# A two-layer block on one core: the first expert routing, done after attention for both batches at once, is split by batch and laid inside other stages

## The edit

The search and list are written for one batch at a time. Batch 0's goes inside batch 1's attention: two rounds in each of the 8 channel halves of the projection part (15 in all), the ties, slots, list and indices in slots 0 to 20 of the output part. Batch 1's goes inside the 16 expert runs of batch 0, two steps a run, so those runs are unrolled on TensorE, VectorE and ScalarE instead of looped. The list is packed in one burst of 32 matmuls instead of step by step. The second layer's modulation rows and columns move to the last slots of batch 0's output part, and expert 0's first weight matrix is split into high and low parts in batch 1's output part. The normalised tokens go to one DRAM tensor for each batch, so that the gather for batch 0 waits for batch 0 alone. The modulation of the gathered tokens moves from VectorE to ScalarE. The core of the diff (declarations, semaphore counts, the moved tie and slot steps, and most removed lines left out):

```diff
+            sp.wait_ge(row_step, 6 + 2 * B)
             load_w1(0)
             load_w2(0)
             sp.wait_ge(r_const, 5)
-            for b in range(B):
-                turn_lists(b)
+            for i in range(GB):
+                store_group(1, i, i % 2, 3 * GB + i + 1)
+                if i == 1:
+                    turn_lists(0)
+            store_prob(1)
+            for u in range(2):
+                sp.wait_ge(n_stored[u], 16 * (1 + G // 2))
+            sp.wait_ge(x_stored, 16 * (G + B))
...
-            next_weights(E, 0)
+            sp.wait_ge(w_lo_made, 4 * E - 2)
+            load_w1(0)
+            turn_lists(1)
+            sp.wait_ge(w_lo_made, 4 * E)
+            load_w2(0)
...
                 if q % (RUNS // B) == 0:
-                    pool.wait_ge(ids_made, 3 * (q // (RUNS // B)) + 3)
+                    b = q // (RUNS // B)
+                    pool.wait_ge(ids_made, 3 * b + 3)
+                    for u in range(2):
+                        pool.wait_ge(n_stored[u], 16 * (1 + GB // 2 * (b + 1)))
+                    pool.wait_ge(x_stored, 16 * (GB + 1) * (b + 1))
...
+            def number_rows(b, k):
+
+                act.wait_ge(c_hot, LS * b + k + 1)
+                if b:
+                    act.wait_ge(packed_ready, b)
+                for a in range(TP):
+                    t = TP * k + a
+                    nc.scalar.activation(hot_ci[:, k, a], hot_c[:, k % 2, a], ACT.Identity, scale=id_col[:, t:t + 1]).then_inc(ci_hot, 1)
...
+                    if b and 0 <= s - LIST_AT < LS:
+                        if s == LIST_AT:
+                            act.wait_ge(r_const, 3)
+                        number_rows(0, s - LIST_AT)
+                    if b and s in W1_AT:
+                        round_weights(0, 0, W1_AT.index(s))
...
+            def modulate_rows(q, u, b):
+
+                act.wait_ge(turned, q + 1)
+                for k in range(K):
+                    nc.scalar.activation(pT[:, k, 0:ROWS[u]], bank[k][:, 0:ROWS[u]], ACT.Identity, scale=mod_col[:, 0, 3, k, b:b + 1],
+                                         bias=mod_col[:, 0, 2, k, b:b + 1]).then_inc(pT_made, 1)
+
+            modulate_rows(0, 0, 0)
...
+                            if m == 3 and not (isinstance(q, int) and q == RUNS - 1):
+                                modulate_rows(q + 1, 1 - r, (q + 1) // (RUNS // B) if isinstance(q, int) else b)
+                            if not b and m in LIST_IN:
+                                for k in list_steps(2 * q + LIST_IN.index(m) - 1):
+                                    number_rows(1, k)
...
-            visits(0)
-            with act.Fori(1, VISITS // 2 - 1) as i:
-                visits(i)
-            visits(VISITS // 2 - 1)
+            for i in range(E // 2):
+                visits(i, 0)
+            with act.Fori(E // 2, E - 1) as i:
+                visits(i, 1)
...
+            def compare(b, r):
+
+                src = cand[:] if r else digit_i[:, 0]
+                for a in range(3):
+                    nc.vector.tensor_scalar(count_out[:, a], probT[:], src[:, a:a + 1].bitcast(f32), None, ALU.is_ge, ALU.add,
+                                            accum_out=count[:, a:a + 1]).then_inc(count_made, 1)
+
+            def open_search(b, from_bank):
+
+                dve.wait_ge(pt_ready, b + 1)
+                if b:
+                    dve.wait_ge(rt_ready, 2)
+                nc.vector.tensor_copy(probT[:], from_bank).then_inc(pt_made, 1)
+                nc.vector.memset(floor_i[:], 0).then_inc(pt_made, 1)
+                dve.wait_ge(pt_made, 2 * b + 2)
+                compare(b, 0)
+
+            def take_digit(b, r, from_bank):
+
+                dve.wait_ge(total_ready, SUMS * b + r + 1)
+                nc.vector.scalar_tensor_tensor(took[:], from_bank, float(CAP), digit_f[:, r], ALU.is_ge, ALU.mult).then_inc(took_made, 1)
+
+            def next_round(b, r):
+
+                n = ROUNDS * b + r
+                dve.wait_ge(took_made, n + 1)
+                nc.vector.tensor_tensor(took_xor[:, 0:1], took[:, 0:1], took[:, 1:2], ALU.bitwise_xor).then_inc(xor_made, 1)
+                nc.vector.tensor_tensor(took_xor[:, 1:2], took[:, 2:3], floor_i[:], ALU.bitwise_xor).then_inc(xor_made, 1)
+                dve.wait_ge(xor_made, 2 * n + 2)
+                nc.vector.tensor_tensor(floor_i[:], took_xor[:, 0:1], took_xor[:, 1:2], ALU.bitwise_xor).then_inc(cand_made, 1)
+                if r < ROUNDS - 1:
+                    dve.wait_ge(cand_made, 2 * n + 1 - b)
+                    nc.vector.tensor_tensor(cand[:], digit_i[:, r + 1], floor_i[:].to_broadcast([P, 3]), ALU.bitwise_xor).then_inc(cand_made, 1)
+                    dve.wait_ge(cand_made, 2 * n + 2 - b)
+                    compare(b, r + 1)
+                else:
+                    dve.wait_ge(cand_made, 2 * n + 1 - b)
+                    at = floor_i[:].bitcast(f32)
+                    nc.vector.tensor_scalar(above[:], probT[:], at, None, ALU.is_gt, ALU.add, accum_out=count[:, 0:1]).then_inc(count_made, 1)
+                    nc.vector.tensor_scalar(equal[:], probT[:], at, None, ALU.is_equal, ALU.add, accum_out=count[:, 1:2]).then_inc(count_made, 1)
+                    dve.wait_ge(count_made, COUNTS * b + 3 * ROUNDS + 2)
+                    nc.vector.tensor_tensor_scan(rank[:], ones[:], equal[:], 0.0, ALU.mult, ALU.add).then_inc(r_step, 1)
+
+            def pick_ties(b, at_floor):
+
+                n = 12 * b
...
+            def list_step(b, k):
+
+                n = LS * b + k
+                if n >= 2:
+                    dve.wait_ge(ci_hot, TP * (n - 1))
+                if b:
+                    dve.wait_ge(packed_ready, b)
+                over_experts(hot_c[:, k % 2], iota_c, CC, lo_tok, k).then_inc(c_hot, 1)
+                over_experts(hot_a[:, k], iota_a, AC, hi_tok, k).then_inc(a_hot, 1)
+
...
+                        h = 2 * (K * i + c)
+                        if b and h == 0:
+                            open_search(0, bank[0][:, 0:P])
+                        elif b:
+                            take_digit(0, h - 1, bank[0][:, 0:3])
+                            next_round(0, h - 1)
...
+                        if b:
+                            take_digit(0, h, bank[0][:, 0:3])
...
+                        if b:
+                            next_round(0, h)
...
+                    if b and s == 1:
+                        pick_ties(0, bank[0][:, 0:2])
+                    if b and s == 3:
+                        number_slots(0, bank[0][:, 0:1])
+                    if b and s == LIST_AT - 1:
+                        copy_slots(0, bank[0][:, 0:P], bank[1][:, 0:P])
+                        dve.wait_ge(r_const, 3)
+                    if b and 0 <= s - LIST_AT < LS:
+                        list_step(0, s - LIST_AT)
+                    if b and s == PACKED_AT:
+                        list_packed(0, bank[1][:, 0:8 * CC])
+                    if b and s == IDS_AT + 1:
+                        list_ids(0, bank[2][:, 0:PV * E])
+                    if b and s - 1 in W1_AT:
+                        split_weights(0, 0, (W1_AT.index(s - 1),))
...
-                    for k in range(K):
-                        nc.vector.tensor_scalar(pT[:, k, 0:n], bank[k][:, 0:n], mod_col[:, 0, 3, k, b:b + 1],
-                                                mod_col[:, 0, 2, k, b:b + 1], ALU.mult, ALU.add).then_inc(pT_made, 1)
...
+            def route(h):
+                if h < 0:
+                    return
+                if h == 0:
+                    open_search(1, bank[1][:, RF:RF + P])
+                elif h <= ROUNDS:
+                    take_digit(1, h - 1, bank[1][:, RF:RF + 3])
+                    next_round(1, h - 1)
+                elif h == 16:
+                    pick_ties(1, bank[1][:, RF:RF + 2])
+                elif h == 17:
+                    number_slots(1, bank[1][:, RF:RF + 1])
+                elif h == 18:
+                    copy_slots(1, bank[0][:, RF:RF + P], bank[1][:, RF:RF + P])
+                elif h == 25:
+                    list_packed(1, bank[1][:, RF:RF + 8 * CC])
+                elif h == 27:
+                    list_ids(1, bank[1][:, RF:RF + PV * E])
+                for k in list_steps(h):
+                    list_step(1, k)
 
...
+                            if not b and m in (0, 5):
+                                route(2 * q - (m == 0))
+                            if m in (2, 7) and more:
                                 split_weights(x + 1, 1 - v, (2 * r + m // 7,))
...
+            def sum_counts(b, r, to):
+                pe.wait_ge(count_made, COUNTS * b + 3 * (r + 1))
+                nc.tensor.matmul(to, same_e[:], count[:], start=True, stop=True).then_inc(total_ready, 1)
...
+            def pack_list(b, to):
+                pe.wait_ge(a_hot, LS * (b + 1))
+                pe.wait_ge(ci_hot, TB * (b + 1))
+                for g in range(2):
+                    for t in range(TB):
```

(219 more changed lines are left out.)

300 lines of the change are left out of this document (108 added, 192 removed).

## The program it belongs to

```python
qkv_out = jnp.einsum('bhnd,bhde->bhne', q, kv)          # kv is summed over all tokens of a batch
x = x + ga * ((qkv_out / (normalizer + 1e-08)) @ Wp + bp)
h = _layernorm(x, axis=-1) * (1 + cb) + sb
capacity = int(Sz * 2.0 / E) + 1                        # 513
scores = softmax(einsum('bsd,ed->bse', h, router_w))
gate_vals, sel_idx = top_k(scores.swapaxes(1, 2), capacity)   # each expert takes 513 tokens of each batch
h = gelu(einsum('becd,edh->bech', h[b_idx, sel_idx], w1) + b1)
y = einsum('bech,ehd->becd', h, w2) + b2
x = x + gb * zeros_like(x).at[b_idx, sel_idx].add(y * gate_vals[..., None])
```

## The kernel as it stood

| | |
|---|---|
| median of 3 executions | 1452.5 us (1451.54 to 1456.9) |
| the profiled execution, its own time | 1453.91 us |
| span of its trace | 1452.2 us |
| mean granted TensorE clock | 0.932 of full |
| PE busy | 1285.5 us (89%) |
| VectorE (DVE) busy | 868.1 us (60%) |
| ScalarE (ACT) busy | 635.7 us (44%) |

### Profiler output for the unedited kernel

The page is one execution under the profiler, slowest core; times in us unless marked ns, Lnnn a source line. Parts: engine busy times, 40 slices in busy tenths (PEclk is TensorE's granted clock), DMA queues, the critical chain, the costliest instruction groups (busy, mean ns, idle before and its releaser), DMA issues.

```text
span 1452.2 us, 24452 instructions
## 1 busy us (share of the span) xinstructions
PE 1285.5 (89%) x7874; PEld 1067.3 (73%) x7875; DVE 868.1 (60%) x2567; ACT 635.7 (44%) x1310; POOL 391.8 (27%) x322
## 2 busy tenths in 40 slices
PE   7989798852699999999998999999985299999996
PEld 4567456631599999999998466666664299999996
DVE  4477455789776666666665357777768533333332
ACT  3322232211577777776774322222210155555552
POOL 1000000100255555555554201111101123333332
PEclk9999799965799999999999999999996599999998
DMA  6002100320344455444453700000001712122220
GB/s 243 1 1 78 40 0 1 110 67 0 119 102 121 130 131 131 123 118 110 129 161 77 297 0 30 30 30 29 29 30 44 295 30 33 31 36 36 35 34 7
DMA packets 79727, 110.67 MB, mean 76 GB/s; under 512 B 13152, under 2 KB 69072, under 8 KB 77488
## 3 DMA queue, kind: packets, MB, share of 16 engines
q1 hardware_dynamic: 58864, 83.44, 16.2%
q0 software_dynamic: 20800, 26.44, 11.0%
HBM read 80.29 MB, written 30.49 MB: 76 GB/s over the span
## 4 chain that ended last, share of the span: by engine, by line
PE 68%; issue 21%; DVE 7%; ACT 1%; POOL 1%; DMA 1%; POOLq 0%; DVEq 0%; ACTq 0%; SPq 0%
PE bank L1780 13%; PE bank L1755 12%; PE bank L1971 10%; PE bank L1994 9%; PE bank L1833 6%; PE bank L1926 2%; PE bank L1842 2%; PE bank L1849 2%; PE bank L1837 2%; PE bank L1930 2%; PE bank L1738 2%; DVE count_out L1060 1%; PE bank L1746 1%; PE bank L1932 1%; PE bank L1893 1%
## 5 line engine op out<-in xcount | busy, mean ns | idle before, releaser
L530 POOL TENSOR_TENSOR rstd<-var_eps,half 128x4 f32<-128x4 f32 x48 | 58.3, 1215 | 544.9 <-DVE var_eps L924 544.9
L1253 DVE TENSOR_TENSOR hid_lo<-hid,hid_hi 128x258 fp32r<-128x258 f32 (+1 forms) x256 | 109.1, 427 | 132.2 <-ACT hid L770 129.7
L596 POOL DMA_INDIRECT acc_dram<-y_out,put_tok x80 | 131.7, 1646 | 171.3 <-DVE y_out L1231 161.3
L766 ACT ACTIVATE hid_hi<-bank,b_now 128x258 fp32r<-128x258 f32 (+1 forms) x256 | 122.5, 478 | 116.3 <-PE bank L1780 113.8
L1780 PE MATMUL bank<-pT_hi,w_hi 128*128 128x256 f32 (+1 forms) x512 | 149.9, 293 | 2.4 <-DVE pT_lo L1193 2.4
L1971 PE MATMUL bank<-oT,w_now 128*128 128x128 f32 x1248 | 147.4, 277 | 0.0
L1755 PE MATMUL bank<-hid_hi,w_hi 128*128 128x256 f32 (+1 forms) x512 | 147.3, 288 | 0.0
L1780 PE MATMUL bank<-pT_hi,w_lo 128*128 128x256 f32 (+1 forms) x512 | 145.2, 284 | 0.0
L1780 PE MATMUL bank<-pT_lo,w_hi 128*128 128x256 f32 (+1 forms) x512 | 144.9, 283 | 0.0
L1971 PEld LDWEIGHTS bank<-oT,w_now 128*128 128x128 f32 x1248 | 144.3, 194 | 0.1
L1755 PE MATMUL bank<-hid_hi,w_lo 128*128 128x256 f32 (+1 forms) x512 | 144.2, 282 | 0.0
(11 more groups left out here) (297 smaller groups left out, 2599.4 us busy)
## 6 DMA issues: line engine op xcount, KB each, us to landing
w_raw<-L_ffn_w_in SPq DMA_DIRECT2D x32, 1024.0 KB
e_w<-ew_in SPq DMA_DIRECT2D x16, 1024.0 KB, 14.6
feat_dram<-feat_n SPq DMA_DIRECT2D x8, 514.0 KB, 3.3
norm_dram<-xn SPq DMA_DIRECT2D x8, 512.0 KB, 3.0
acc_dram<-X SPq DMA_DIRECT2D x8, 512.0 KB, 3.8
y_dram<-X SPq DMA_DIRECT2D x8, 512.0 KB, 3.0
X<-L_attn_x_in SPq DMA_DIRECT2D x1, 2048.0 KB, 17.3
X<-acc_dram SPq DMA_DIRECT2D x1, 2048.0 KB, 8.3
```

Of the source, the lines that this page charges most:

```text
L596: nc.gpsimd.indirect_dma_start(out=acc_dram, out_offset=rows_at(put_tok, q, j), in_=y_out[0:n, q % 2, j], in_offset=None, bounds_check=B * ...
L766: nc.scalar.activation(hid_hi[:, m, 0:n], bank[2 + m % 3][:, 0:n], ACT.Gelu, bias=b_now[:, v, m:m + 1]).then_inc(hid_hi_made, 1)
L1253: nc.vector.tensor_tensor(hid_lo[:, m, 0:n], hid[:, m % 4, 0:n], hid_hi[:, m, 0:n].bitcast(f32), ALU.subtract).then_inc(hid_lo_made, 1)
```

## Measured

Faster: a run takes 3.5% less time than it did.

| | before | after |
|---|---|---|
| median | 1452.02 us | 1401.38 us |
| all executions | 1451.09 to 1456.9 (4) | 1400.47 to 1402.82 (4) |
| span of the profiled execution | 1452.2 us | 1398.5 us |
| mean granted TensorE clock | 0.932 | 0.952 |

The ratio is 0.9646, with a 95% interval of 0.9622 to 0.9669: the kernel is 50.6 us faster by the medians.

The account below looks back on a forecast made before the run. The prediction took the serial routing stretch of 86 us, its end set by VectorE's small instructions, to leave the path: 84 - 13 - 11 - 6 - 10 = 44 us gained, so 1408 us, between 1388 and 1429.

Parts of the forecast that it names:

- 4 us left over: Seam between last prob and first expert matmul: turning, modulating and splitting the first tokens stays, some 4 us.
- 40 given back: Costs of the moved work where it goes: 13 + 11 + 6 + 10 us, against a gross gain of 84 us.
- Projection part: Batch 1's projection: 34 us of search rounds against 24 us free on VectorE, costing 13 us with round trips.
- the overflow: Projection stretch of 55 us: rounds exceed VectorE's free time by 10 us, 13 with round trips.
- Output part: Batch 1's output stretch: some 16 us of ties, slots and list enter, 41 of 60 us busy, costing 11 us.
- Second layer's rows and columns: Batch 0's tail, partly idle: the second layer's rows (10.5 us) and columns move there, costing 6 us.
- Expert runs: Expert runs, TensorE without idle time: about 54 added matmuls cost 6.5 us and waits for VectorE some 3.5, together 10.
- The 3.5: Expert runs: TensorE's waits for VectorE cost some 3.5 us, with VectorE going from 68% to about 85%.
- Clock: First 24 expert matmuls: 5.18 us before, against 0.12 us each at full clock, so about 2 us come back.
- The danger that the prediction named: VectorE 3 us behind in each of 16 runs, 50 us more in batch 1's attention: about 1472 us; slower, chance 0.04.

## Afterwards

### Why the prediction was right, and which of its terms were too large

**The main cause.** The kernel became faster because the first routing, a chain of small VectorE instructions of 86.1 us with TensorE busy for 28.2 of it, left the path: 3.6 us remain between the last prob and the first expert matmul, 82.4 less. What the moved work costs where it went is 28.8 us by the trace: 9.5 and 9.1 in the projection and the output part of batch 1's attention, 3.6 ahead of it, 6.6 in the expert runs. The prediction said this, with 4 us left over and 40 given back, and forecast 1408 us; 1401.4 was measured. The path was right; of the prices, one was about right, and three were too high, two of them with a wrong reason.

**Which half of the split gives the gain.** With batch 0's routing alone put back behind the attention, the kernel took 1441.2 us. So hiding batch 0's routing in batch 1's attention is worth 40 us (1441.2 to 1401.4), and all the rest of the change, batch 1's routing in the expert runs above all, 12 (1453.0 to 1441.2). A serial stretch for one batch still is 62.5 us, because the chain is one of instruction costs, hops between engines and DMA turns that a second batch largely shares. The stretch for two was only 23.6 us longer, and part of that is the extra small instructions of its rounds and the second layer's rows. The split without hiding batch 0 was worth a quarter of the gain.

**Projection part: predicted 13 us, measured 9.5.** The prediction put 34 us of rounds into 24 us that VectorE had free, an overflow of 10 us, and added 3 of round trips. The step that failed is the overflow. The 24 us were those of a window of 55 us; the whole part, 78.7 us before, had 37.1 free. A round for one batch took 2.0 us alone, not 2.3, and that holds its hops to TensorE: VectorE's busy time rose by 23.4 us (41.6 to 65.0 of 88.2), so it is not full. The 9.5 us are 5.1 in which TensorE waits in order for counts, five times, and 4.4 by which its busy time grew (74.2 to 78.6); with 14 of the 15 rounds left out, the waits for counts are gone and the part is 7.3 us shorter. That 13 came near is luck.

**Output part: predicted 11 us, measured 9.1.** VectorE's busy time there rose from 36.1 to 48.9 us, and TensorE's from 44.1 to 49.6 at a lower granted clock (0.92 to 0.85). The other 3.6 us are TensorE's waits, of which 2.4 is one for the indices, behind the DMA turns of the list. With batch 0's routing put back behind the attention the part took 54.8 us, so 6.6 of the 9.1 came with the routing; the weight split stayed, at a clock of 0.88. How the remaining 2.5 divide between the split and the clock is open.

**Second layer's rows and columns: predicted 6 us, measured 5.5.** They are 12.8 us of TensorE time at the end of batch 0's attention, in a stretch where it had waited much for VectorE's normalisation: before the change it was busy for 7.05 us from 147 to 157 and for 4.18 us from 157 to 165, at a granted clock of 0.50. From the transposes of the last normalised tokens to batch 1's first matmul it takes 20.6 us with them, 15.1 without. Batch 1 started only 3.6 us later, for the trace after the change came to this stretch 1.9 us earlier, which was gained in the work ahead of the moved rows; no run shows whether the change or the execution did that.

**Expert runs: predicted 10 us, measured 6.6.** The prediction had 6.5 for about 54 added matmuls at the mean price of an expert matmul (0.12 us), and 3.5 for waits on VectorE. Without batch 1's routing the stage was 3.3 us shorter: the 54 added matmuls, most of 3 or 68 columns against 256 or 258, cost 0.06 us each, half of the price taken. The 3.5 is the other step that failed. Waits on VectorE in steady runs do not occur: between 330 and 740 us TensorE shows no wait at all, with VectorE at 81% in the first 100 us (forecast about 85), and with the modulation back on VectorE (88%) the stage took 422.1 us instead of 421.6. Of the 3.3 us that are not routing, 1.5 is a wait in the first run: the load of the second expert's weights is issued only behind the store of batch 1's last prob, ScalarE rounds them ahead of the next gelu, and TensorE waits for that gelu. With batch 0's routing put back behind the attention that wait is gone, and the stage took 420.4 us. The remainder is some 0.06 us in each run, also in the runs of batch 1, that carry no routing (25.65 us for two of them, before 25.55); its cause is open. So 3.5 against 3.3 is luck too.

**Clock: predicted 2 us back, measured none.** The first 24 expert matmuls took 5.16 us (319.97 to 325.13), before 5.18. The granted clock is 0.50 in the 3.6 us ahead of them, so they still start at the lower level, and over them it is 0.53 (0.56 before). TensorE waits there for the first tokens to be modulated and split (2.3 us), and in the 15 us ahead for the indices (2.4), the last normalised tile (1.3) and the gather (1.0).

In sum, the forecast was 84 - 40 = 44 us, and the traces show 82.4 - 28.8 = 53.6 (50.6 by the medians): 1.6 us less saved, for no clock came back, and 11.2 less given back, of which 1.9 is the earlier arrival at batch 0's last tokens. The danger that the prediction named, VectorE falling behind by 3 us in each of 16 runs and 50 us more in batch 1's attention, did not come: no such waits in the runs, and 18.6 us in the attention.

### What to carry to other kernels

A serial chain of small instructions is best priced by its length, and its hidden form by the waits that it puts into the engine that bounds the host stage: busy time added to a second engine cost nothing where that engine was not full (81% and 88% in the expert runs) and each hand-over had slack, and 5.1 us where hand-overs came late (the counts, on a VectorE busy for 65.0 of 88.2 us). Take the room of a stage from the whole stage and not from a window in it (37 us free here, and not 24). Where two batches share such a chain, splitting them saves little by itself (at most 23.6 of 86.1 us here); the gain comes when the first batch's chain finds a stage to hide in. Steps placed between large matmuls cost what their own matmuls take (0.06 us each here), not the mean matmul (0.12).

### What the runs showed of the hardware

The DMA turns of the list weigh about a fifth of the search (30.4 us): in the run with batch 0's routing behind the attention, the list's two moves and the index step take 6.6 us (346.9 to 353.5) for about 17 KB each way. The Trainium skill, "DMA: Bandwidth & Descriptors", section on the anatomy of one DMA, states a fixed cost of about 2 us for a DMA issued from GpSimd, whatever its size, besides the time for its bytes. The third piece of the first gather, of 2 tokens, landed 2.33 us after its issue here, which is near it; the first piece, of 128 tokens, took 4.4 us.

The second layer, unchanged, took between 652.3 and 657.0 us in the profiled executions. Differences of 4 us between single traces are therefore read by stage, and not from the span.
